# Moving work from VectorE to ScalarE, TensorE and a stack row in an adaLN transformer block

**Profiler page.** How to read it: one execution, slowest core, us unless ns; L and a number is a source line. 1 busy time by engine, 2 the same in 40 slices (tenths; PEclk the granted TensorE clock), 3 DMA queues, 4 the chain that set the end, 5 groups by cost and what they waited for, 6 DMA issues and landing times.

```text
span 599.7 us, 19022 instructions
## 1 busy us (share of the span) xinstructions
PE 533.6 (89%) x6243; PEld 462.7 (77%) x6243; DVE 494.6 (82%) x1687; ACT 278.9 (47%) x570; POOL 345.2 (58%) x334
## 2 busy tenths in 40 slices
PE   3758898998998898898988988798999999999998
PEld 3746676776776776776766766577999999999998
DVE  6858999999999999999999999975566765776564
ACT  2305645555555556545555556464342243224230
POOL 1557888888779779779788788891121112112100
PEclk9957999999999999999999999899999999999999
DMA  8677487478577586685695684600000100100011
GB/s 297 194 154 112 114 119 151 113 106 145 118 114 149 108 129 134 110 141 124 107 152 117 112 140 110 87 20 1 19 18 17 35 17 17 35 17 17 17 35 37
DMA packets 39074, 56.35 MB, mean 94 GB/s; under 512 B 4968, under 2 KB 31752, under 8 KB 39048
## 3 DMA queue, kind: packets, MB, share of 16 engines
q1 hardware_dynamic: 38096, 54.55, 46.2%
q10 hardware_dynamic: 952, 1.47, 0.7%
HBM read 35.02 MB, written 20.97 MB: 93 GB/s over the span
## 4 chain that ended last, share of the span: by engine, by line
PE 38%; DVE 35%; issue 17%; DMA 5%; SPq 3%; DVEq 2%; ACT 0%
DVE shifted L616 20%; PE attn_ps L791 5%; PE attn_ps L790 5%; PE attn_ps L792 5%; DVE qk L589 3%; DVE row_max L616 3%; PE scores_ps L790 3%; PE scores_ps L791 3%; PE scores_ps L792 3%; PE trans_ps L790 3%; PE trans_ps L792 2%; PE trans_ps L791 2%; DMA bias<-in_mask_SxS_ff_dram 2%; DMA stack<-qk_parts 2%; DVE v_ones L608 2%
## 5 line engine op out<-in xcount | busy, mean ns | idle before, releaser
L290 POOL TENSOR_TENSOR shifted<-shifted,row_max 128x512 f32<-128x512 f32 x256 | 272.1, 1088 | 67.9 <-DVE row_max L616 67.0
L386 ACT ACTIVATE probs_t<-trans_ps 128x512 f32<-128x512 f32 x256 | 139.0, 595 | 136.3 <-PE trans_ps L856 134.6
L616 DVE CUSTOM_DVE_ANT_0 shifted<-scores_ps,bias 128x256 f32<-128x256 f32 x512 | 185.5, 417 | 13.9 <-PE scores_ps L840 10.4
L840 PE MATMUL scores_ps<-stack 48*128 48x256 f32 x512 | 66.9, 337 | 30.2 <-DVE row_max L616 21.8
L856 PE MATMUL trans_ps<-ident,shifted 64*128 64x64 f32 x2048 | 88.6, 226 | 0.9 <-issue 0.7
L363 ACT ACTIVATE hT<-job_y,mod 128x256 f32<-128x256 f32 x64 | 32.6, 560 | 118.3 <-PE job_y L799 110.9
L279 POOL TENSOR_TENSOR ln_rs<-ln_ve,minus_half 128x2 f32<-128x2 f32 x32 | 22.4, 700 | 111.7 <-DVE ln_ve L500 111.6
L856 PEld LDWEIGHTS trans_ps<-ident,shifted 64*128 64x128 f32 x2048 | 81.6, 142 | 3.6 <-issue 1.7
L840 PEld LDWEIGHTS scores_ps<-stack 48*128 48x128 f32 x512 | 41.3, 192 | 51.9 <-issue 46.5
L870 PE MATMUL attn_ps<-probs_t,v_ones 128*32 128x256 f32 x1024 | 70.3, 393 | 1.2 <-ACT probs_t L386 1.2
L790 PE MATMUL attn_ps<-w_hi,gelu_hi 128*128 128x256 f32 x240 | 68.6, 286 | 0.0
(11 more groups left out here) (136 smaller groups left out, 1254.8 us busy)
## 6 DMA issues: line engine op xcount, KB each, us to landing
stack<-qk_parts SPq DMA_DIRECT2D x192, 128.0 KB, 4.7
qk_parts<-qk SPq DMA_DIRECT2D x128, 128.0 KB
tokens<-in_x_dram SPq DMA_DIRECT2D x16, 256.0 KB, 5.3
out_dram<-result SPq DMA_DIRECT2D x15, 256.0 KB, 2.2
probs_t<-in_L_cond_Wmlp_dram SPq DMA_DIRECT2D x1, 1024.0 KB, 9.2
result<-in_L_cond_Wmlp_dram SPq DMA_DIRECT2D x4, 256.0 KB, 5.4
shifted<-in_L_cond_Wqkv_dram SPq DMA_DIRECT2D x1, 768.0 KB, 6.9
shifted<-in_L_cond_Wss_dram SPq DMA_DIRECT2D x1, 512.0 KB, 4.3
```

Source lines behind the costliest of these rows:

```text
L290: pool.tensor_tensor(s, s, row_max[:, u, :].unsqueeze(2).to_broadcast([P, 2, S]), ALU.subtract).then_inc(shift_done, 1)
L386: act.activation(pair[:, :, 64 * half:64 * half + 64], trans_ps[half][:].rearrange("p j (t r) -> p (j t) r", r=64), ACT.Exp).then_inc(exp_ ...
L616: dve.tensor_tensor_reduce(out=shifted[:, u % 8, qt], in0=scores_ps[SCORE_BANKS[u]][:, qt], in1=bias[:, qt], scale=1.0, scalar=-FLT_MAX, o ...
L840: last = pe.matmul(scores_ps[SCORE_BANKS[2 * p + half]][:, qt], stack[rows, p // 4, 0, p % 4, qt * P:(qt + 1) * P], stack[rows, p // 4, 1, ...
```

**Starting point.**

- median of 3 runs: 601.88 us (600.53 to 604.0)
- profiled execution: 601.5 us, span 599.7 us
- busy, share of the span: PE 89%, DVE 82%, POOL 58%, ACT 47%
- DMA: 56.35 MB, mean 94 GB/s

**Computes.**

```python
def _adaln(x, c, Wss, bss):
    mu = jnp.mean(x, axis=-1, keepdims=True)
    var = jnp.mean((x - mu) ** 2, axis=-1, keepdims=True)
    h = (x - mu) * jax.lax.rsqrt(var + LN_EPS)
    ss = _linear(jax.nn.silu(c), Wss, bss)
    s, sh = jnp.split(ss, 2, axis=-1)
    return (1.0 + s)[:, None, :] * h + sh[:, None, :]
h = _adaln(x, t_vec, Wss1, bss1)
qkv = _linear(h, Wqkv, bqkv).reshape(B, L, 3, nh, hd)
...
scores = jnp.einsum('bhqd,bhkd->bhqk', q, k) / jnp.sqrt(jnp.asarray(hd, x.dtype))
scores = scores + attn_mask + attn_bias
big_neg = jnp.finfo(scores.dtype).min
scores = jnp.where(key_padding_mask[:, None, None, :], big_neg, scores)
w = jax.nn.softmax(scores, axis=-1)
attn_out = jnp.einsum('bhqk,bhkd->bhqd', w, v)
...
x = x + _linear(attn_out, Wproj, bproj)
h2 = _adaln(x, t_vec, Wss2, bss2)
m = _linear(jax.nn.gelu(_linear(h2, Wmlp1, bmlp1), approximate=False), Wmlp2, bmlp2)
return x + m
```

**Patch.** Key padding is written once as an extra row of the stack (ones on the query side, 0 or a very negative score on the key side), so the bias is no longer rebuilt for each batch. ScalarE instead of VectorE normalises the tokens (a scale and a bias computed by a small VectorE operation), evacuates and installs v, and writes the high part of h by a second pass over the transposed tokens. b_v is no longer added to v: its product with the projection weights is added to the projection bias at the start, and that bias enters the projection through one more matmul per tile; the GpSimd addition of it goes. The attention output is transposed into attn_ps and job_x instead of job_x and job_y. The core of the diff:

```diff
-    ROWS = 3 * D
+    ROWS = 3 * D + 1
+    PAD_SCORE = -2.0 ** 127
...
-    parts = nc.dram_tensor("qk_parts", (B, 2, 4, D, HALF, S), F32, kind="Internal").ap()
+    parts = nc.dram_tensor("qk_parts", (B, 2, 4, D + 1, HALF, S), F32, kind="Internal").ap()
...
             load_w2(0)
 
+            sp.wait_ge(pad_rows_ready, 2)
+            for t in range(2):
+                for part, rows in ((Q_LO, pad_rows[:, 0]), (K_HI, pad_rows[:, 1])):
+                    sp.dma_start(parts[:, t, part, D], rows.unsqueeze(1).to_broadcast([B, HALF, S])).then_inc(pad_saved, 16)
...
-                        for r, sides in ((0, slice(Q_HI, K_HI + 1)), (1, slice(Q_HI, K_LO + 1, 2)), (2, slice(Q_LO, K_HI + 1, 2))):
+                        for r, n, sides in ((0, D, slice(Q_HI, K_HI + 1)), (1, D, slice(Q_HI, K_LO + 1, 2)),
+                                            (2, D + 1, slice(Q_LO, K_HI + 1, 2))):
                             row = 64 * half + r * D
...
+                            src = parts[bass.ds(b, 1), t, sides, 0:n, heads].rearrange("o x d m n -> d (o x) (m n)")
+                            sp.dma_start(stack[row:row + n, t].rearrange("d s m n -> d s (m n)").bitcast(F32),
                                          src).then_inc(stack_loaded[t], 16)
...
-            def add_b_proj(b):
-                pool.wait_ge(xhat_ready, 2 * b + 2)
-                xb = tokens[:, bass.ds(b, 1)].rearrange("p o t c -> p (o t) c")
-                pool.tensor_tensor(xb, xb, b_proj_row[:].unsqueeze(1).to_broadcast([P, TT, H]),
-                                   ALU.add).then_inc(x_biased, 1)
-
...
+            pool.memset(pad_rows[:, 0], 1.0).then_inc(pad_rows_ready, 1)
+            pool.wait_ge(ld_pad, 16)
+            pool.tensor_scalar(pad_rows[:, 1], pad_keys[:], PAD_SCORE, None, ALU.mult).then_inc(pad_rows_ready, 1)
...
-                    if u == 7 and not first and chunk is None:
-                        add_b_proj(b + 1)
...
-            for row, src in ((b_v_row, b_qkv[2 * H:3 * H]), (b_proj_row, b_proj), (b_2_row, b_mlp2)):
+            for row, src in ((b_proj_row, b_proj), (b_2_row, b_mlp2)):
                 act.dma_start(row[:], src.rearrange("(o n) -> o n", o=1).to_broadcast([P, H])).then_inc(ld_cols, 16)
-            act.dma_start(pad_keys[:], key_padding.rearrange("(o b) n -> o b n", o=1).to_broadcast([P, B, S])).then_inc(ld_cols, 16)
...
+            def normalize_x(i):
+
+                act.wait_ge(ln_shift, i + 1)
+                wait(act, x_transposed, i)
+                act.nop(nofuse=True)
+                xb = tokens[:, bass.ds(i, 1)].rearrange("p o t c -> p (o t) c")
+                for t in range(TT):
+                    act.activation(xhat[:, t], xb[:, t], ACT.Identity, scale=ln_rs[:, t:t + 1],
+                                   bias=ln_nm[:, t:t + 1]).then_inc(xhat_ready, 1)
+
+            def modulate_into(dst, b, layer, done):
+                for t in range(CT):
+                    act.activation(dst[:, t], job_y[:, t], ACT.Identity,
+                                   scale=mod[:, 4 * layer + t, bass.ds(b, 1)],
+                                   bias=mod[:, 4 * layer + CT + t, bass.ds(b, 1)]).then_inc(done, 1)
...
+            def modulate_high(b):
+
+                act.wait_ge(x_transposed, b + 1)
+                wait(act, h_split, b)
+                wait(act, v_products, b)
+                act.nop(nofuse=True)
+                modulate_into(hT_hi, b, 0, h_rounded)
+
+            def evacuate_v(b):
+                act.wait_ge(v_products, b + 1)
+                wait(act, v_installed, b)
+                act.activation(v_next[:], job_x[:], ACT.Copy).then_inc(v_evacuated, 1)
+
+            def install_v(b):
+
+                act.wait_ge(v_evacuated, b + 1)
+                wait(act, attended, GROUPS * b)
+                act.activation(v_ones[:, :, :, 0:D], v_next[:].rearrange("p t (h d) -> p t h d", d=D),
+                               ACT.Copy).then_inc(v_installed, 1)
...
+                    if s == 2 and nxt2 and qk:
+                        normalize_x(b + 2)
...
+                    if s == 3 and cur and qk:
+                        install_v(b)
+                    if s == 3 and nxt:
+                        evacuate_v(b + 1)
+                    if s == 4 and nxt2:
+                        modulate_high(b + 2)
+                    if s == 5 and nxt2:
                         modulate(b + 2, b + 2, 0)
...
+            def shift_of(i):
+
+                dve.wait_ge(ln_rstd, i + 1)
+                wait(dve, xhat_ready, 2 * i)
+                dve.scalar_tensor_tensor(ln_nm[:], ln_mv[:, :, 0], -1.0, ln_rs[:], ALU.mult, ALU.mult).then_inc(ln_shift, 1)
+
             def round_h(i):
                 dve.wait_ge(h_modulated, 2 * i + 2)
-                dve.tensor_copy(hT_hi[:], hT[:]).then_inc(h_rounded, 1)
-
-            def split_h(i, rounded=False):
-                if not rounded:
-                    round_h(i)
-                dve.wait_ge(h_rounded, i + 1)
+                dve.tensor_copy(hT_hi[:], hT[:]).then_inc(h_rounded, 2)
+
+            def split_h(i):
+                dve.wait_ge(h_rounded, 2 * i + 2)
+                dve.wait_ge(h_modulated, 2 * i + 2)
...
-            def make_bias(b):
-
-                wait(dve, maxed, 2 * UNITS * b)
-                pad = pad_keys[:, bass.ds(b, 1)].to_broadcast([P, TT, S])
-                dve.scalar_tensor_tensor(bias[:], pad, -FLT_MAX, base_bias[:], ALU.mult, ALU.add).then_inc(bias_ready, 1)
+            shift_of(1)
...
-                ps = (job_x, job_y)[qt][:].rearrange("p a b -> p (a b)").rearrange("p (h e) -> p h e", e=32)
+                ps = (attn_ps, job_x)[qt][:].rearrange("p a b -> p (a b)").rearrange("p (h e) -> p h e", e=32)
...
+            dve.wait_ge(b_v_products, 1)
+            dve.wait_ge(ld_cols, 16 * 2)
+            dve.tensor_tensor(b_proj_row[:], scores_ps[2][:, 0], b_proj_row[:], ALU.add).then_inc(b_proj_ready, 1)
+            dve.wait_ge(b_proj_ready, 1)
+            dve.tensor_scalar(b_proj_row[:], b_proj_row[:], 1.0 / 64, None, ALU.mult).then_inc(b_proj_ready, 1)
+            dve.wait_ge(b_proj_ready, 2)
+            dve.tensor_copy(proj_bias[:], b_proj_row[:]).then_inc(b_proj_ready, 1)
+            dve.wait_ge(b_proj_ready, 3)
+            dve.tensor_tensor(proj_bias[64:P], b_proj_row[64:P], proj_bias[64:P].bitcast(F32),
+                              ALU.subtract).then_inc(b_proj_ready, 1)
...
-                        ln_normalize(b + 2, b + 2)
+                        shift_of(b + 2)
                     if s == 2 and chunk is not None:
                         ln_normalize(B + chunk, chunk)
-                    if s == 3 and cur and qk:
-                        install_v(b)
-                    if s == 3 and nxt:
-                        evacuate_v(b + 1)
                     if s == 4 and prev:
...
-                    if s == 5 and nxt2:
-                        dve.wait_ge(v_products, b + 2)
-                        round_h(b + 2)
                     if s == 5 and chunk == 0:
...
-                    if s == 7 and nxt:
-                        make_bias(b + 1)
+                        split_h(B)
                     if s == 7 and prev:
                         first_residual(b - 1)
-                    if s == 7 and nxt:
-                        dve.wait_ge(bias_ready, b + 2)
...
             def k_tiles(b):
-                pe.wait_ge(h_modulated, 2 * b + 2)
+                pe.wait_ge(h_split, b + 1)
...
+                if g == 0:
+                    wait(pe, normalized, 2 * b)
...
                     pe.wait_ge(attn_evacuated, 2 * b + 2)
+                else:
                     wait(pe, n_split, b)
-                else:
-                    wait(pe, x1_ready, b)
                 for g in range(GROUPS):
-                    last = pe.transpose((job_x, job_y)[qt][:, g // 2, (g % 2) * P:(g % 2 + 1) * P],
+                    last = pe.transpose((attn_ps, job_x)[qt][:, g // 2, (g % 2) * P:(g % 2 + 1) * P],
                                         attn_t[:, g, qt * P:(qt + 1) * P], ident[:])
                 last.then_inc(o_transposed, 1)
 
@@ -895,8 +934,9 @@
...
+                    pe.matmul(job_y[:, t], ones_r[:], proj_bias[:], start=True, stop=False)
                     last = products(job_y[:, t], [(attnT_hi[:, c, rows], attnT_lo[:, c, rows], wproj_hi[:, c],
-                                                   wproj_lo[:, c]) for c in range(CT)])
+                                                   wproj_lo[:, c]) for c in range(CT)], begun=True)
...
+            pe.wait_ge(ld_proj, 16)
+            pe.wait_ge(b_v_ready, 1)
+            for c in range(CT):
+                last = pe.matmul(scores_ps[2][:, 0], b_v_cols[:, c], wproj_raw[:, c], start=(c == 0), stop=(c == CT - 1))
+            last.then_inc(b_v_products, 1)
```

More of the change, by code:

```diff
@@ L80, in build_block @@
         mod = sb("mod", [P, 8, B])
-        bias_cols = sb("bias_cols", [P, 20])
+        bias_cols = sb("bias_cols", [P, 22])
```

(124 more changed lines are left out.)

12 lines of the change are left out of this document (removed).

**Predicted.** VectorE was taken to bound the kernel at 22.9 us a batch, with TensorE next at about 20.6. At 21.2 us a batch, 1.7 us gained in each of 15 batches gave about 25 us: 577 us, range 563 to 592.

**Outcome.** New time over old: 1.3463, so slower.

The changed kernel takes 810.67 us (median of 4 runs, 810.03 to 811.54) against 602.1 us before (now the median of 4 runs): a ratio of 1.3463, 95% interval 1.3421 to 1.3505. The profiled execution took 811.14 us with a span of 809.3 us.

What follows compares the result with a forecast made beforehand.

Steps and rivals of the forecast that it cites:

- the sum: Attention batches: 22.9 us a batch becomes 21.2 us, 1.7 us gained in each of 15 batches, about 25 us.
- other loads: Start of the kernel: changed loads there, with a few dependent steps for the folded bias, should hardly move the time.
- VectorE as the limit of the kernel before: Attention batches, 60 to 380 us: VectorE sets the pace of 22.9 us a batch, busy 39.09 of 40 us.
- The forecast was 17.3: VectorE per batch: 5.4 us of work removed, a 0.4 us shift added, some 17.3 us needed.
- TensorE next, at about 20.6 us a batch: Attention batches: TensorE limits next, 20.1 us a batch plus two bias matmuls, so the full 5 us can't come out.
- the 0.6 us allowed for hand-overs: Attention batches: gaps from v through ScalarE and one shared accumulator bank, within the 21.2 us taken for a batch.
- The way to the other side that the prediction named: ScalarE's queue delays v and attention transposes; TensorE loses 0.5 us a batch net, giving 610 us; slower had chance 0.09.

**Why the prediction was wrong.**

The forecast was 577 us (563 to 592), faster by about 25 us; the kernel took 810.67 us, after 602.1 us before the change.

**The main cause is the padding row, as a load.** The change lets four loads a batch bring 17 partition rows instead of 16, and a load of 17 rows was carried by one DMA engine of the sixteen: while TensorE waited, 13 packets of 4 KB passed in 2 us at 6.6% of 16 engines. The first half of the stack then landed 16.84 us after its last load was issued, and TensorE stood some 10.1 us in each batch. Behind that wait its clock was low (0.81 of full speed in the mean), so that it was busy 23.7 us a batch, and 21.6 us where the 17-row loads were taken out. These two, 10.1 and 2.1 us, are nearly all of the 12.3 us by which a batch was longer (36.2 against 23.9 us). With the 17th row loaded by a transfer of its own the kernel took 613.74 us; with 18 rows 611.78 us; and the kernel before, given nothing but the 17-row loads, took 806.71 us in one run. These three leave no room for another main cause.

The Trainium skill's page "DMA: Bandwidth & Descriptors", section "Why a DMA increments its semaphore by 16 and not by 1", says that a DMA is put on the largest number of engines up to 16 that divides the slowest dimension of both its sides. By that rule 17 rows go to one engine, and the trace agrees with its 6.6%; it gives 9 engines for 18 rows, of which the runs show only that the single stream is gone.

**The step that failed** is one that was left out: the sum had VectorE, TensorE, ScalarE and GpSimd and no term for the loads of the stack. It spoke of loads for the kernel's start alone ("other loads"); those of each batch stood at nothing, and no reason was given. They cost 196.9 of the 208.6 us. The trace before could have raised the question, since DMA was at 0.72 of a stretch and the stack had to be saved and loaded within a batch.

**Without the 17-row loads the forecast would have failed too.** The change with the row loaded apart took 613.74 us, 2% more than the kernel before. The two steps below show which part of the sum held and which did not.

**VectorE as the limit of the kernel before: right.** It was busy 22.4 of 23.1 us a batch, and without the 17-row loads it fell to 18.7 us. The forecast was 17.3. Of the 1.4 us between them 0.3 is the shift (the small operation that makes ScalarE's bias for the normalisation), put at 0.4 us, which took 0.74. Part of the rest is overlap: the durations of VectorE's groups add up to more than its busy time, by 4.0 us a batch before and 3.5 us after, so those of the removed lines overstated what they free. What then remains was not traced.

**TensorE next, at about 20.6 us a batch: right at full clock; the 0.6 us allowed for hand-overs was mis-sized.** With the load mended a batch took 23.9 us, not 21.2: TensorE was busy 21.6 us and idle 2.3 us. Some 0.8 us of the busy time is its clock, which in about every second batch was at the 1.2 GHz level for a while behind two waits. Most of its waits on VectorE had become waits on ScalarE, which stood 1.8 us a batch for VectorE's shift, and in whose one queue normalisation, exponentials and the attention output stand ahead of v. With only the evacuation and install of v back on VectorE the kernel took 599.23 us; with only normalisation back 592.72 us. In both TensorE ran at full clock, busy 20.8 and 20.6 us a batch, the figure of the forecast, and idle 1.9 and 1.7 us.

**The way to the other side that the prediction named**, ScalarE delaying v so that TensorE stands more than VectorE saved, was given 610 us, and 613.74 us is close to it. That closeness is in part luck. ScalarE's queue did hold TensorE up, as the two runs with work taken out of it show. But TensorE did not stand longer than before the change: 2.3 us a batch after 2.6, and 1.0 us for v after 1.3. What made a batch 0.9 us longer than before was its busy time, 21.6 us after 20.5, most of it the lower clock, which the prediction did not speak of. And all this is a small part of the slowdown, 11.6 of 208.6 us.

**What stays open.** How the 1.7 us of TensorE's idle time that remain with normalisation back on VectorE could be taken away; why the same two waits brought the clock down in some batches and not in others; and the folded bias alone, the high part of h on ScalarE alone, and v and normalisation both back on VectorE were not run.

**What to carry to other kernels.**

Before you add a row to a transfer, look at how its row count divides over the DMA engines: here the 17th row, put alone into the kernel before, took it from 600.86 to 806.71 us, and with a transfer of its own, or an 18th row beside it, the changed kernel lost 197 or 199 us of its 810.67. Read a slow load with the DMA share of its own wait: here one busy engine of sixteen showed as 6.6% and looked like an idle DMA system. And when an engine is relieved, ask not only which engine is next in busy time but in which place of which queue the moved work will stand: normalisation on ScalarE stood in that one queue for VectorE's shift, with v behind it, and the kernel was 21.0 us slower than with normalisation left on the fuller engine.

**What the runs showed of the hardware that was not expected.**

- A load on one engine holds up the others of its queue: the token load of 256 KB landed after 19.0 us (median), 5.3 us before and 3.9 us with the padding row loaded apart, and the longest issue of a stack load took 6.25 us where it was 1.75 before.
- TensorE's clock fell to its 1.2 GHz level (0.50 from 218 to 220 us) after two short waits, 0.55 us for the tokens and 1.01 us for v, with work between them; in the next batch the same two waits left it at 1.00. The kernel before waited 1.29 us at one time for v, and its clock stayed at 1.00 through the attention stage.
- VectorE's shift on 128x2 elements took 742 ns in the batches, more than a 128x256 pass of the bias and maximum (418 ns). It was not slow by itself: before the batches, at 18.8 and 39.4 us, it took 160 and 151 ns. In each of the 13 batches from 60 to 380 us it began while a GpSimd subtraction was running and ended with it, as at 213.37 us in the run with the padding row loaded apart (the second of the two GpSimd operations ends at 213.36):

```profile
212.63 0.74 DVE L571 SCALAR_TENSOR_TENSOR ln_nm<-ln_mv,ln_rs 128x2 f32<-128x2 f32 x1
...
211.32 2.04 POOL L298 TENSOR_TENSOR shifted<-shifted,row_max 128x512 f32<-128x512 f32 x2 [0.35 <-DVE row_max L662]
```
